# A deformable-convolution block with experts: the first group's samples placed inside the last offset steps

**Profiler page.** One profiled execution on the slowest core, in us unless ns is written; L12 is line 12 of the kernel. 1 busy time (PEld: TensorE's weight loads), 2 busy tenths in 40 slices (PEclk: granted clock), 3 DMA queues, 4 the chain that ended last, 5 costly groups with the idle time before them and its releaser, 6 DMA issues.

```text
span 3114.4 us, 73726 instructions
## 1 busy us (share of the span) xinstructions
PE 3018.9 (97%) x22944; PEld 2800.4 (90%) x22944; DVE 2782.3 (89%) x7881; ACT 2058.3 (66%) x3818; POOL 1387.3 (45%) x1166
## 2 busy tenths in 40 slices
PE   6996899999999999999999999999999999999998
PEld 6895799999999999999999999999999999999997
DVE  5787999999999999999999999999999999999984
ACT  6673666666666666676666666666666666667664
POOL 0004654544544455544545545454445545544430
PEclk9997999999999999999999999999999999999999
DMA  8887877777776777767777677677777777776750
GB/s 248 248 236 235 307 231 233 224 230 231 233 230 224 237 224 233 228 228 227 235 230 231 227 230 230 223 231 230 232 235 230 229 232 229 228 229 227 230 162 14
DMA packets 247780, 703.03 MB, mean 226 GB/s; under 512 B 41115, under 2 KB 74803, under 8 KB 247355
## 3 DMA queue, kind: packets, MB, share of 16 engines
q0 software_dynamic: 165888, 604.05, 60.1%
q1 hardware_dynamic: 81851, 98.46, 10.4%
HBM read 647.54 MB, written 54.87 MB: 226 GB/s over the span
## 4 chain that ended last, share of the span: by engine, by line
PE 86%; ACT 5%; DVE 3%; DMA 2%; SPq 2%; issue 2%; ACTq 0%; DVEq 0%; POOL 0%
PE ps L953 24%; PE ps L968 23%; PE ps L984 22%; PE ps L925 11%; ACT moe L473 2%; DMA sets<-xc 2%; PE ps L1025 2%; SPq L261 1%; PE ps L938 1%; DVE samp L676 1%; PE ps L1037 1%; ACT h_hi L485 1%; ACT work L393 1%; PE ps L878 1%; PE ps L1011 0%
## 5 line engine op out<-in xcount | busy, mean ns | idle before, releaser
L354 POOL DMA_INDIRECT work<-table,set_a x576 | 672.9, 1168 | 943.1 <-DVE samp L676 600.3
L354 POOL DMA_INDIRECT work<-table,set_b x576 | 712.1, 1236 | 680.4 <-DVE samp L676 571.7
L519 ACT ACTIVATE sT_hi<-ps 128x512 fp32r<-128x512 f32 x576 | 344.8, 599 | 815.3 <-PE ps L925 815.1
L953 PE MATMUL ps<-cw,sT_hi 128*128 128x256 f32 x4608 | 867.4, 285 | 0.3 <-ACT sT_lo L446 0.2
L953 PEld LDWEIGHTS ps<-cw,sT_hi 128*128 128x128 f32 x4608 | 739.2, 189 | 38.4 <-DVE sT_lo L682 2.2
L968 PE MATMUL ps<-tnT_hi,big 128*128 128x512 f32 x2048 | 765.1, 414 | 1.8 <-ACT moe L488 1.8
L984 PE MATMUL ps<-big,h_hi 128*128 128x256 f32 x4096 | 746.8, 280 | 6.1 <-DVE moe L714 6.0
L676 DVE SCALAR_TENSOR_TENSOR samp<-work,set_a,samp 128x256 f32<-128x256 f32 x1728 | 720.8, 476 | 7.3 <-ACT samp L440 4.2
L676 DVE SCALAR_TENSOR_TENSOR samp<-work,set_b,samp 128x256 f32<-128x256 f32 x1728 | 717.1, 476 | 3.9 <-ACT samp L440 0.8
L984 PEld LDWEIGHTS ps<-big,h_hi 128*128 128x128 f32 x4096 | 637.6, 188 | 15.6 <-issue 5.4
L953 PE MATMUL ps<-cw,sT_lo 128*128 128x256 f32 x2304 | 651.1, 283 | 0.0
(11 more groups left out here) (114 smaller groups left out, 3303.5 us busy)
## 6 DMA issues: line engine op xcount, KB each, us to landing
table<-work SPq DMA_DIRECT2D x128, 256.0 KB, 4.2
work<-in_x SPq DMA_DIRECT2D x32, 512.0 KB, 4.9
xc<-in_x SPq DMA_DIRECT2D x32, 512.0 KB, 5.8
out<-moe SPq DMA_DIRECT2D x64, 256.0 KB, 3.0
work<-table,set_a POOLq DMA_INDIRECT x576, 5.2
work<-table,set_b POOLq DMA_INDIRECT x576, 5.3
moe<-in_w SPq DMA_DIRECT2D x2, 2048.0 KB, 8.8
sets<-xc SPq DMA_DIRECT2D x32, 90.0 KB, 4.1
```

The lines of the kernel that those rows point to most:

```text
L354: pool.indirect_dma_start(out=work[:, n % SLOTS, :], out_offset=None, in_=table_flat, in_offset=bass.IndirectOffsetOnAxis(ap=set_sb[n // H ...
L519: act.activation(sT_hi[:, m % 2, :, :, :].rearrange("p q k n -> p (q k n)"), bank(m % 2), ACT.Copy).then_inc(s_shi, 1)
L953: ins = pe.matmul(ps[:, 2 + j // 2, (j % 2) * C:(j % 2 + 1) * C], h[:, m % 2, q, k, :], cw[:, t, k, part * C:(part + 1) * C], start=False, ...
```

**Starting point.**

| what | value |
|---|---|
| median of 3 runs | 3118.8 us (3118.49 to 3120.44) |
| the profiled execution's own time | 3116.2 us |
| its span | 3114.4 us |
| TensorE busy | 3018.9 us (97%) |
| VectorE busy | 2782.3 us (89%) |
| ScalarE busy | 2058.3 us (66%) |
| GpSimd busy | 1387.3 us (45%) |

**Computes.**

```python
# x: (4, 256, 64, 64) float32; 9 taps, 8 experts of hidden size 256, top 2
offset = conv3x3(_ln_c(x), offset_w) + offset_b             # 18 channels: dy, dx for each tap
# deformable convolution: at every output position and tap sample _ln_c(x) at
# (base + offset) bilinearly from four corners (zero outside), then contract with the weights
out = einsum('bckhw,ock->bohw', sampled, weight) + bias
x = x + out
t = _to_tokens(x)
n = _ln_t(t)
probs = softmax(n @ router_w.T); top 2, weights normalised
moe = n + sum_e combine_e * (gelu(n @ w1[e] + b1[e]) @ w2[e] + b2[e])
x = _from_tokens(t + moe)
```

**Change tried.** TensorE, VectorE and ScalarE do the closing steps up to step 33 as before and then enter the first group's samples; the closing steps from 34 on are done one behind each of its first pairs. The splits of the expert weights and the bias move to later pairs (4 and 8 for the high parts, 6 and 10 for the low). All 18 low parts of the first group are made by TensorE and ScalarE. The load buffers of the opening move to other slots of `work`, so that slots 0 to 2 are free during the opening; the first three gathers start in it, and the next six each as its slot is free. The first group's set and input are loaded in the opening. The scratch of the coordinates leaves `xc`.

```diff
+A_OPEN = G + 2
+M_HIGH, M_LOW = (4, 8), (6, 10)
...
+    table_first = table[0:1, :, :, :, :].rearrange("b y x h (c o) -> (b y x h c) o", o=1)
...
-        xin = [work[:, q:q + 1, :].rearrange("p s (k n) -> p (s k) n", k=CC) for q in (0, 1)]
+        xin = [work[:, q:q + 1, :].rearrange("p s (k n) -> p (s k) n", k=CC) for q in (3, 4)]
-        xtok, xnorm = [tok4(2), tok4(3)], [tok4(4), tok4(5)]
-        offs_sb = work[0:OM, 8, 0:ROWS * PX].rearrange("p (r x) -> p r x", r=ROWS)
+        xtok, xnorm = [tok4(5), tok4(6)], [tok4(7), tok4(8)]
+        offs_sb = moe[0:OM, 0, 0:ROWS * PX].rearrange("p (r x) -> p r x", r=ROWS)
-        spare = xc[:, :, :].rearrange("p k n -> p (k n)")
-        _, pos, flr, gt, clp, w_hi1, w_lo0 = [spare[:, 72 * n:72 * (n + 1)] for n in range(7)]
...
+        pos, flr, gt, clp, w_hi1, w_lo0 = [moe[:, 0, 528 + 72 * n:528 + 72 * (n + 1)] for n in range(6)]
+        set_out, t36 = sm(48, 2 * WI).rearrange("p (s n) -> p s n", s=2), sm(48 + 2 * WI, 36)
...
+        def pe_makes_low(i, m):
+            return (isinstance(i, int) and i == 0) or m in LOW_PE
+        def low_count(i, m, of):
+            if isinstance(i, int) and i == 0:
+                return m + 1
+            return (PAIRS if of is LOW_PE else 0) + len(of) * (i - 1) + of.index(m) + 1
...
 # SyncE
             for i in range(A_PEEL):
+                if i == A_LAG + 1:
+                    sp.wait_ge(s_set, 16)
+                    load_set(0, 0)
+                    load_set(0, 1)
+                    load_again(0)
                 phase_a(i, i % 2)
...
             for i in range(G - 2, A_STEPS):
                 phase_a(i, i % 2, False)
-                if i == G:
-                    sp.wait_ge(s_set, 16 * (G - A_LAG + 1))
-                    load_set(0, 0)
-                    load_set(0, 1)
-                if i == G + A_LAG - 2:
-                    ...
-                    sp.dma_start(stage_e, w2).then_inc(s_stage, 16)
+            sp.wait_ge(s_ehi, 1)
+            sp.wait_ge(s_elo, 1)
+            sp.dma_start(stage_e, w2).then_inc(s_stage, 16)
             sp.wait_ge(s_b2, 1)
             sp.dma_start(cbias, ...).then_inc(s_cb, 16)
-            sp.wait_ge(s_set, 16 * G)
-            load_again(0)
 # GpSimd
-            for q in range(2):
-                pool.wait_ge(s_tab[q], 16 * 4 * (G // 2))
-            pool.wait_ge(a_t2, G)
+            pool.wait_ge(a_xn, GPI + 4)
             def gathers(i, first):
                 for n in range(TAPS):
-                    if first and n == SLOTS - 1:
-                        pool.wait_ge(a_ot, G)
+                    if first and n == 3:
+                        pool.wait_ge(a_t1, G)
+                    if first and n == 5:
+                        pool.wait_ge(a_xn, G)
+                    if first and n == 7:
+                        pool.wait_ge(a_t2, G)
+                        for q in range(2):
+                            pool.wait_ge(s_tab[q], 16 * 4 * (G // 2))
...
 # ScalarE
-            for i in range(G, G + O_LAG):
+            for i in range(G, A_OPEN):
                 phase_a(i, i % 2)
-            experts_high(0)
-            act.activation(b2_hi, b2_sb, ACT.Copy).then_inc(s_b2hi, 1)
...
-                    if samp_ and m - 1 in LOW_PE:
+                    if samp_ and m >= 1 and pe_makes_low(i, m - 1):
                         samples_low(i, m - 1)
...
-                    if first and m == 4:
-                        experts_high(1)
+                    if first and A_OPEN + m < G + O_LAG:
+                        phase_a(A_OPEN + m, (A_OPEN + m) % 2)
+                    if first and m in M_HIGH:
+                        experts_high(M_HIGH.index(m))
+                    if first and m == M_HIGH[0]:
+                        act.activation(b2_hi, b2_sb, ACT.Copy).then_inc(s_b2hi, 1)
 # VectorE
-            for i in range(G, A_STEPS):
-                if i == G + A_LAG - 1:
-                    experts_low(0)
-                    ...
+            for i in range(G, A_OPEN):
                 phase_a(i, i % 2)
...
-                    if samp_ and m - 1 in LOW_DVE:
+                    if samp_ and m >= 1 and not pe_makes_low(i, m - 1):
                         samples_low(i, m - 1)
...
-                    if first and m == 5:
-                        experts_low(1)
+                    if first and A_OPEN + m < A_STEPS:
+                        phase_a(A_OPEN + m, (A_OPEN + m) % 2)
+                    if first and m in M_LOW:
+                        experts_low(M_LOW.index(m))
+                    if first and m == M_LOW[0]:
+                        bias_parts()
...
             phase_b(0, True, False, False, True)
+            dve.wait_ge(s_set, 16 * G)
 # TensorE
-            for i in range(G, A_STEPS):
+            for i in range(G, A_OPEN):
                 phase_a(i, i % 2)
-            pe.wait_ge(a_set, G)
-            pe.wait_ge(s_b2, 1)
...
-                    if samp_ and m in LOW_PE:
+                    if samp_ and pe_makes_low(i, m):
                         low_pair(i, m)
+                    if first and A_OPEN + m < A_STEPS:
+                        phase_a(A_OPEN + m, (A_OPEN + m) % 2)
```

More of the change, by code:

```diff
@@ L123, in build @@
         comb24 = cst[:, 0:TILES * 3 * NE].rearrange("p (j e) -> p j e", j=TILES)
-        spare = xc[:, :, :].rearrange("p k n -> p (k n)")
-        _, pos, flr, gt, clp, w_hi1, w_lo0 = [spare[:, 72 * n:72 * (n + 1)] for n in range(7)]
-        flr_i = spare[:, 504:576].bitcast(i32)
-        t36 = spare[:, 576:612]
-        set_out = spare[:, 612:612 + 2 * WI].rearrange("p (s n) -> p s n", s=2)
+        pos, flr, gt, clp, w_hi1, w_lo0 = [moe[:, 0, 528 + 72 * n:528 + 72 * (n + 1)] for n in range(6)]
+        set_out, t36 = sm(48, 2 * WI).rearrange("p (s n) -> p s n", s=2), sm(48 + 2 * WI, 36)
+        flr_i = sm(84 + 2 * WI, 72).bitcast(i32)
         samp_flat = samp[:, :, :, :].rearrange("p a q c -> p (a q c)")
@@ L177, in wait_low @@
                 i, m = i - 1, m + PAIRS
-            of, s = (LOW_PE, s_slp) if m in LOW_PE else (LOW_DVE, s_slo)
-            e.wait_ge(s, len(of) * i + of.index(m) + 1)
+            by_pe = pe_makes_low(i, m)
+            e.wait_ge(s_slp if by_pe else s_slo, low_count(i, m, LOW_PE if by_pe else LOW_DVE))
         class Chain:
@@ L266, in phase_a, with load_set, load_again @@
                                  set_out).then_inc(s_set, 16)
-            for i in range(A_PEEL):
+            def load_set(i, h):
+                sp.dma_start(set_sb[h][:, :], sets[ds(i, 1), h, :, :].rearrange("a p n -> (a p) n")).then_inc(s_setl[h], 16)
+            def load_again(i):
+                b, g = i // GPI, i % GPI
+                src = x.rearrange("b (k p) n -> b p k n", p=P)[ds(b, 1), :, :, ds(g * TOK, TOK)]
+                sp.dma_start(xc[:, :, :], src.rearrange("a p k n -> (a p) k n")).then_inc(s_xc, 16)
+            for i in range(A_PEEL):
+                if i == A_LAG + 1:
[3 more added lines that the diff above has]
+                    load_again(0)
                 phase_a(i, i % 2)
@@ L276, in _ @@
                     phase_a(2 * two + q, q)
[L277 to L283, removed]
             def store(i, c):
@@ L292, in _ @@
                 phase_a(i, i % 2, False)
-                if i == G:
-                    sp.wait_ge(s_set, 16 * (G - A_LAG + 1))
-                    load_set(0, 0)
-                    load_set(0, 1)
-                if i == G + A_LAG - 2:
-                    sp.wait_ge(s_ehi, 1)
-                    sp.wait_ge(s_elo, 1)
-                    sp.dma_start(stage_e, w2).then_inc(s_stage, 16)
+            sp.wait_ge(s_ehi, 1)
+            sp.wait_ge(s_elo, 1)
+            sp.dma_start(stage_e, w2).then_inc(s_stage, 16)
             sp.wait_ge(s_b2, 1)
             sp.dma_start(cbias, bass.AP(conv_b.tensor, 0, [[0, P], [1, C]])).then_inc(s_cb, 16)
-            sp.wait_ge(s_set, 16 * G)
-            load_again(0)
             def phase_b(i, samp_, prev, tail, next_):
@@ L354, in gathers @@
                     pool.indirect_dma_start(
-                        out=work[:, n % SLOTS, :], out_offset=None, in_=table_flat,
+                        out=work[:, n % SLOTS, :], out_offset=None, in_=table_first if first else table_flat,
                         in_offset=bass.IndirectOffsetOnAxis(
@@ L401, in phase_a @@
                     act.wait_ge(a_oc, o + 1)
+                    if isinstance(i, int) and o == 0:
+                        act.wait_ge(s_cwlo, 3)
                     if not isinstance(i, int) or o >= 1:
@@ L444, in samples_low @@
             def samples_low(i, m):
-                act.wait_ge(s_neg, len(LOW_PE) * i + LOW_PE.index(m) + 1)
+                act.wait_ge(s_neg, low_count(i, m, LOW_PE))
                 act.activation(sT_lo[:, m % 2, :, :, :].rearrange("p q k n -> p (q k n)"),
@@ L508, in phase_b @@
                             first_corner(i + 1, 0, False)
-                    if samp_ and m - 1 in LOW_PE:
```

(19 more changed lines are left out.)

**Forecast.** VectorE was taken to bound the first group: free at about 248 us, 67 us of work gives 315; adding 5, 4 and 2 gives near 326 against 337.0. So 3118.8 - 11 = 3108 us, range 3099 to 3115.

**Outcome.** New time over old: 1.0586, so slower.

| | before | after |
|---|---|---|
| median, us (5 runs each) | 3119.34 (3118.49 to 3120.91) | 3303.34 (3298.89 to 3304.57) |
| ratio, 95% interval | | 1.0586 (1.0575 to 1.0598) |
| the profiled execution's own time, us | 3116.2 | 3303.34 |
| its span, us | 3114.4 | 3301.4 |
| last product of the first group, us from the start | 337.0 | 348.0 |

The kernel is 184 us slower. Two things show in the last two rows: the first group ends 11.0 us later instead of earlier, and each of the 29 groups from the end of group 2 to the end of group 31 takes 6.1 us more, together 175.5 us. VectorE's loop over these groups has the same instructions as before.

A forecast was written before the change was run, and what follows sets the result against it.

The forecast's parts named there:

- the steady groups are unchanged: In the main loop after the first group: the change leaves the time of each group as it was.
- The forecast gain: At the end of the first group: near 326 us against 337.0, a gain of 11 us that the whole kernel keeps.
- VectorE is free for the first samples at about 248 us: End of the opening: samples can start behind step 33, whose coordinates reach their last block at 247.3 us.
- early transfers delay the opening by about 2 us: In the opening: transfers started early delay the last sets and the opening, about 2 us added.
- Four interleaved steps: Among the first group's samples: coordinate steps of about 3 us, 12 us together, plus 5 us for rounds and set landings.
- The rest of the group bound by VectorE: First group: VectorE owes products, 8.8 us of expert subtractions, 2 us of bias and evacuation; second expert weights add 4 us.
- VectorE's products keep their duration: First group's samples: 108 products at 0.40 us busy each, 44.0 us in all, the rate measured before the change.
- a shift of the first group's end stays to the end: From the second group's start, 337.0 us before: everything shifts as a block, so the end gains the same amount.
- The risk that the prediction named for the slower side: First group: interleaved rounds, about 10 us each, and expert loads, 8 us each, chain engines; 3126 us; chance of slower 0.08.

**Why the prediction was wrong.**

**The main cause** is a step that the prediction did not look at: it said that the steady groups are unchanged. Their instructions are, and their time is not. The change takes 13 low parts of VectorE out of the code ahead of the main loop and puts one wait in, and so VectorE's loop of 345 instructions begins at instruction 698 of its program instead of 710. With 12 instructions that do nothing put back ahead of it, the changed kernel took 3128.6 us instead of 3303.3 us. The kernel before, with 116 such instructions and nothing else, took 3300.1 us, and with 128 of them 3120.9 us, against 3120.0 us without any. So the place of the loop, modulo 128 instructions or a divisor of that, costs 175 us of the 184 us.

**How 12 instructions cost 6.1 us a group.** The slow programs make 5 additional instruction transfers of 8192 bytes in each turn of the loop, the fast ones none. VectorE then waits for its own code twice a turn: 3.08 us on average from its branch back to the next instruction, where the kernel before took 0.32 us, and another 2.7 us four instructions later, in the middle of a pair. That is some 5.6 us of the 6.1 us a turn. By the page, its idle time ahead of the products of `set_a` rose from 7.3 to 157.9 us over the execution, which is 5.2 us a turn.

The places of the stops fit blocks of 128 instructions. At the turn at 1172 us the five transfers start at 1168.67 and 1172.01 us, inside the stops, at 1174.57 us, just behind the second, and at 1208.21 and 1236.30 us; over the turns the last two come when VectorE is some 143 and some 268 instructions into the loop. That is how a loop would look that begins about four instructions ahead of the edge of a block and lies in four of them; 12 instructions later it would begin behind that edge and fit into three. That the engine holds four blocks and fetches one ahead would explain both the none and the five, but the traces do not show what it holds.

VectorE is not the busiest engine, but everyone stands on it. At the turn at 1172 us GpSimd's next gather waits 6.98 us until VectorE has emptied a slot, the DMA engines fall from 264 GB/s to nothing, TensorE runs out of samples for 4 us, and its granted clock, at the higher level until then, is at the lower one (0.50) from 1178 to 1180 us and back at the higher one behind that.

**Ruled out:** that the change's own work slowed the groups. With the loop back in its place the changed kernel's groups take 87.2 us against 87.1 us.

**The forecast gain itself also failed.** With its loop back in place the changed kernel took 3128.6 us, still 1.0028 (1.0017 to 1.004) of the 3120.0 us of the kernel before, where a gain of 11 us was forecast. The first group was to end at 326 us and ended at 348.0 us; three terms of the sum were too small, by 8.5, 7.5 and 6.2 us in the trace of the changed kernel:

- *VectorE is free for the first samples at about 248 us, and early transfers delay the opening by about 2 us.* It came to them at 258.5 us. The opening was late by some 2 us from the step in which SyncE waited 3.0 us for the first set to land before it loaded it again; by some 7 us from the steps behind the first three gathers, where VectorE waited up to 5.1 us for the landing of the sets; and by 10 us when the last sets had to land beside the next gathers (3.28 us of waiting). With the loop back in place and these three gathers held back until the last transposes of the opening, step 30 was 0.4 us late, against 9.4 us without the hold (6.6 us in the changed kernel as it is), so the early gathers cost what the opening had lost by then, and the early load of the set, which stayed in, cost nothing that lasted. Step 33 was still 6.4 us late (13.4 us without the hold), and the kernel took 3126.0 us against 3128.6. (Before the change the landing of a set took up to 8.14 us there, but VectorE itself waited at most 4.1 us for one, so this stretch had less to give than that figure suggests.)
- *Four interleaved steps, with 5 us added for the rounds through TensorE and ScalarE.* From the first sample to the fourth step's end it took 34.3 us, where the terms gave 4 x 2.44 + 12 + 5 = 26.8 us. VectorE waited 3.42, 4.24 and 2.36 us for TensorE's small products of the offsets, 10.0 us where 5 had been put in. TensorE was at the lower level of its clock there (0.50 at 285 us).
- *The rest of the group bound by VectorE, with 4 us for the second expert weights.* It took 55.2 us, where the terms gave 14 x 2.44 + 8.8 + 2 + 4 = 49.0 us. VectorE waited 11.5 us for ScalarE's first corners between 290 and 350 us, in eight waits, where 4 us had been put in. The longest, 5.0 us, is the one that was foreseen: ScalarE splits the second expert weights for 3.6 us ahead of those samples. The low parts no longer cost VectorE 0.68 us each, but ScalarE waited 14.5 us for TensorE's share of them between 250 and 350 us. TensorE's granted clock was 0.80 on average from 300 to 350 us, where the kernel before had 0.93. How much of the other waits is due to the low parts and how much to the clock was not tried.

What was right: that VectorE's products keep their duration (475 ns before, 477 ns after), and that a shift of the first group's end stays to the end: with the loop back in place the first group ended 10.0 us later than before, and the whole execution 12.4 us. The risk that the prediction named for the slower side, interleaved steps chained through TensorE and ScalarE at the low clock, is in the trace, but with 7.5 us over the terms, and it is not the main loss.

**What to carry to other kernels.**

Before a loop is called unchanged, count the instructions ahead of it on each engine; where its place moves, look at the packets of the instruction queue in the profile, and put in a few instructions that do nothing as a test before anything else is concluded from the time. An edit outside a loop can cost more inside it than the edit is worth. Transfers that are started early in a stretch full of transfers are not free: look for who waits there for a landing. The engine that a profile names behind a wait can have been ready when the waiting one was still without its code: look at the first instruction behind the branch, which waits for no other engine.

**What the runs showed of the hardware that was not expected.**

- The instruction transfers that VectorE's loop adds are of 8192 bytes; the 22 on the other instruction queue are of 16384 bytes in the traces before and after. A loop of 345 instructions ran without any further transfer when it began at instruction 710 or 838 of the program, and with 5 in each turn when it began at 698 or 826.
- An engine that was 89% busy before held up all others by 6.1 us a turn with some 5.6 us of waiting for code. The profile shows only part of that as "issue" (91.9 / 29 = 3.2 us a turn); most of the rest is put down to ScalarE (69.8 us in 34 waits, before 5.0 us in 4). What costs the last 0.5 us a turn, the restart of the gathers or TensorE's lower clock, is not shown.
